# Second-layer probabilities turned by VectorE in 32x32 blocks and a bounce through DRAM, second queries stacked by GpSimd, row scatters issued apart

## What was changed

Of the second layer, TensorE's transposes go. VectorE turns each scaled tile in place in 32x32 blocks; SyncE sends it to a DRAM buffer in four transfers of 128 KB, whose contiguous pieces are 64 floats (256 bytes), and, when all four tiles of the unit are there, fetches it back in four transfers with 4 KB for each partition, so that the keys come to lie on the partitions. ScalarE takes the upper part from SBUF, and GpSimd the rest. The keys of the second layer's scores are read in an order that fits this. The last tile of each L unit is scaled by ScalarE instead of GpSimd, and the exponentials no longer wait for transposes there but for the rest of the tile whose buffer they take.

The three DMA copies that stack the queries of the second pair of heads become three GpSimd copies in the slot after their projection. The two scatters of a row of reciprocals are issued together, and the row is fetched by a step of its own, later in the queue's order. VectorE takes over the rest of y0 and O0 from GpSimd, part of the group statistics is made a slot apart, and the second half of the L values ("vb") moves from slot 30 to slot 32 of its picture.

```diff
...
-PRO_DO = {1: ["x0", "x1"], 3: ["q0"], 12: ["VS"], 23: ["y0"], 30: ["y1"], 33: ["O0"]}
+PRO_DO = {1: ["x0", "x1"], 3: ["q0"], 12: ["VS"], 14: ["q1"], 20: ["y0"], 27: ["y1"], 33: ["O0"]}
 NEXT_FILL = {0: "K0", 1: "Q0", 7: "Va", 9: "Vb", 11: "K1", 17: "Q1"}
-THIS_FILL = {15: "W0", 16: "W1", 24: "g0", 25: "g1", 27: "va", 30: "vb"}
+THIS_FILL = {15: "W0", 16: "W1", 24: "g0", 25: "g1", 27: "va", 32: "vb"}
 THIS_DO = {10: ["O1a"], 14: ["O1b"], 16: ["s0"], 17: ["s1"], 18: ["m0", "h0", "m1", "h1"]}
 END_FILL = {15: "W0", 16: "W1", 17: "G1", 19: "G2", 24: "g0", 25: "g1", 26: "va", 28: "vb"}
 END_DO = {2: ["O0"], 10: ["O1a"], 14: ["O1b"], 16: ["s0"], 17: ["s1"], 19: ["m0", "h0", "m1", "h1"]}
...
         for s in EARLY:
             slots[start + s].early = True
@@ -198,12 +198,19 @@
 
...
+        def turned_keys(u, jt):
+
+            return probs[:, buf(u, jt // 2), :].rearrange("p (a e s) -> p e a s", e=2, s=32)[:, jt % 2]
...
@@ -415,14 +430,6 @@
                 for k in (k_hh, k_ll):
                     copy(k[high, even, :].bitcast(F32), k[low, even, :].bitcast(F32), k_dup[pair])
 
-            def stack_q(n):
-
-                sp.wait_ge(lo_done, at("lo_done", ("Q1", n)))
-                copy(q_st[low, 3, :].bitcast(F32), q_st[high, 2, :].bitcast(F32), q_moved)
-                copy(q_st[high, 3, :].bitcast(F32), x_stage[high, :], q_moved)
-                sp.wait_ge(q_moved, ((n + 1) * Q_COPIES - 1) * 16)
-                copy(q_st[high, 2, :].bitcast(F32), x_stage[low, :], q_moved)
-
...
@@ -431,18 +438,36 @@
                 for cc in range(CC):
                     sp.dma_start(resid_of(n)[:, cc, :], x_t[n, cc]).then_inc(resid_loaded, 16)
 
-            def spread_row(u, reuse=None):
+            def send_row(u):
 
                 sp.wait_ge(rden_unit, at("rden_unit", u))
                 row, cols = rows[u[2]].rearrange("(t p) -> p t", p=P), u[2] * IT
                 sp.dma_start(row[:, 0:2], rden[:, cols:cols + 2], allow_slow_non_contiguous=True).then_inc(row_sent, 16)
+                sp.dma_start(row[:, 2:4], rden[:, cols + 2:cols + 4], allow_slow_non_contiguous=True).then_inc(row_sent, 16)
+
+            def spread_row(u, reuse=None):
+
+                sp.wait_ge(row_sent, 32 * at("rden_unit", u))
                 if reuse:
                     sp.wait_ge(S[reuse[0]], at(*reuse))
-                sp.dma_start(row[:, 2:4], rden[:, cols + 2:cols + 4], allow_slow_non_contiguous=True).then_inc(row_sent, 16)
-                sp.wait_ge(row_sent, 32 * at("rden_unit", u))
                 part = row_rows(u)
                 sp.dma_start(row_of(u)[part, :], rows[u[2]:u[2] + 1].to_broadcast([part.stop - part.start, HALF])
                              ).then_inc(row_back[u[2]], 16)
+
+            def send_tile(u, it):
+
+                sp.wait_ge(turned, at("turned", (u, it)))
+                for q in range(4):
+                    to = bounce[u[2], :, :, it, q, :].rearrange("a r x -> r a x")
+                    sp.dma_start(to, probs[32 * q:32 * q + 32, buf(u, it), :].rearrange("p (a x) -> p a x", x=64)
+                                 ).then_inc(sent[u[2]], 16)
+
+            def fetch_tiles(u):
+
+                sp.wait_ge(sent[u[2]], 4 * 16 * at(f"sent{u[2]}", (u, IT - 1)))
+                for j in range(IT):
+                    sp.dma_start(probs[:, buf(u, j), :], bounce[u[2]].rearrange("(b j) r t q x -> j b r (t q x)", b=4)[j]
+                                 ).then_inc(back[u[2]][j], 16)
 
             def store(u):
 
@@ -471,45 +496,76 @@
                              allow_slow_non_contiguous=True).then_inc(vec_loaded, 16)
 
             duplicate_k(0, 0)
...
-                stack_q(n + 1)
-                spread_row(("H", 1, 0, n + 1))
+                send_row(("H", 1, 0, n + 1))
                 if n < END - 1:
                     sp.wait_ge(split_lo, at("split_lo", ("h1", n)))
                     load_x(n + 2, 0)
+                spread_row(("H", 1, 0, n + 1))
+                send_row(("H", 1, 1, n + 1))
                 spread_row(("H", 1, 1, n + 1), reuse=("o_scaled", ("H", 0, 1, n + 1)))
+                send_row(("H", 2, 0, n + 1))
                 spread_row(("H", 2, 0, n + 1), reuse=("o_scaled", ("H", 1, 0, n + 1)))
                 if n < END - 1:
-                    sp.wait_ge(split_lo, at("split_lo", ("y0", n + 2)))
+                    for it in range(IT):
+                        send_tile(l1_units(n)[0], it)
+                    fetch_tiles(l1_units(n)[0])
+                    for it in range(IT):
+                        send_tile(l1_units(n)[1], it)
+                    sp.wait_ge(first_lo, at("first_lo", ("y0", n + 2)))
                     load_x(n + 2, 1)
+                    fetch_tiles(l1_units(n)[1])
                     store(l1_units(n)[0])
...
                         pe.wait_ge(exp_done, at("exp_done", old))
                 return ring[i % 2]
 
+            def in_blocks(a, cc, half):
+
+                return a[:, cc, :].rearrange("p (j b r) -> p b j r", j=JT, b=4)[:, 2 * half:2 * half + 2]
+
...
                         last = products(dst[:, keys], [
-                            (l[:, cc, q], r[:, cc, keys]) for cc in range(CC)
+                            (l[:, cc, q], in_blocks(r, cc, j)) for cc in range(CC)
                             for l, r in ((g_hi, a_h), (g_hi, a_l), (g_lo, a_h))])
                 last.then_inc(ring_full, 1)
...
                 if value_tile(s):
                     values(value_tile(s))
-                if sl.tile:
+                if sl.tile and sl.tile[0][0] == "H":
                     transposes(sl.tile)
                 if sl.stat and sl.stat[0] != "G2":
                     stat(sl.stat)
@@ -774,9 +830,12 @@
             def exponent(tile):
                 u, it = tile
                 act.wait_ge(max_done, at("max_done", tile))
-                if it == 0 and UNITS.index(u) >= 2:
-
-                    act.wait_ge(t_full, at("t_full", (UNITS[UNITS.index(u) - 2], JT - 1)))
+                old = UNITS[UNITS.index(u) - 2] if UNITS.index(u) >= 2 else None
+                if old and old[0] == "L":
+                    act.wait_ge(plo_done, at("plo_done", (old, 2 * it + 1)))
...
-                        i = at("t_full", (u, jt))
-                        act.wait_ge(t_full, i)
+                        i = at("thi_done", (u, jt))
+                        act.wait_ge(t_full, at("t_full", (u, jt)))
                         if i > 4:
                             act.wait_ge(pv_done, i - 4)
                         upper(pt_hi[:, jt % 4, :], tbank[jt % 2][:, :]).then_inc(thi_done, 1)
                 if not sl.early:
                     if softmax_tile(s):
                         exponent(softmax_tile(s))
+                    for tile in norm_tiles(s, True):
+                        b = buf(*tile)
+                        act.wait_ge(rden_done, at("rden_done", tile))
+                        upper(probs[:, b, :], probs[:, b, :], scale=rden[:, b:b + 1]).then_inc(norm_last, 1)
+                    if sl.tile and sl.tile[0][0] == "L":
+                        for u, jt in jts(sl.tile):
+
+                            i = at("thi_done", (u, jt))
+                            act.wait_ge(back[u[2]][jt // 2], 16 * at(f"back{u[2]}{jt // 2}", u))
+                            act.wait_ge(pv_done, i - 4)
+                            upper(pt_hi[:, jt % 4, :].rearrange("p (a s) -> p a s", s=32),
+                                  turned_keys(u, jt)).then_inc(thi_done, 1)
                     for key in sl.do:
...
+                if name in ("x0", "y0"):
                     dve.wait_ge(split_hi, at("split_hi", key))
-                    lower(chan_lo[:, 0, :], stage_of(name), chan_hi[:, 0, :]).then_inc(x0_lo, 1)
+                    lower(chan_lo[:, 0, :], stage_of(name), chan_hi[:, 0, :]).then_inc(first_lo, 1)
+                elif name == "O0":
+                    dve.wait_ge(split_hi, at("split_hi", key))
+                    hi, lo = og_of(n)
+                    lower(lo[:, 0, :], o_f[:, 0, :], hi[:, 0, :]).then_inc(attn_lo, 1)
                 elif name == "VS":
...
+            def turn(tile):
+
+                b = buf(*tile)
+                if tile[1] == IT - 1:
+                    dve.wait_ge(norm_last, at("norm_last", tile))
+                else:
+                    dve.wait_ge(norm_done, at("norm_done", tile))
+                nc.vector.transpose(probs[:, b, :], probs[:, b, :]).then_inc(turned, 1)
+
...
             for s, sl in enumerate(SLOTS):
+                for tile in norm_tiles(s - 1, True) if s else []:
+                    turn(tile)
                 if softmax_tile(s):
                     maximum(softmax_tile(s))
+                for name, n in SLOTS[s - 1].do if s else []:
+                    if name == "s1":
+                        spread_about_group(n)
                 for tile in norm_tiles(s, False):
                     reciprocal(tile)
                 if sl.early:
@@ -1072,24 +1162,27 @@
...
```

(134 more changed lines are left out.)

17 lines of the change are left out of this document (7 added, 10 removed).

## What the kernel has to compute

```python
# layer 0, with x of shape (16, 256, 32, 32)
xt = x.reshape(B, C, H * W).transpose(0, 2, 1)
qkv = (xt @ Wp.T + bp).reshape(B, -1, NUM_HEAD, 3 * D_K)
q, k, v = jnp.split(qkv, 3, axis=-1)
attn = softmax(einsum('bihd,bjhd->bijh', q, k) * D_K ** -0.5, axis=2)
res = einsum('bijh,bjhd->bihd', attn, v).reshape(B, -1, NUM_HEAD * D_K)
x = (res @ Wo.T + bo + xt).transpose(0, 2, 1).reshape(B, C, H, W)
# layer 1
h = group_norm(x, norm_w, norm_b)                    # 8 groups
q, k, v = split(einsum('oc,bchw->bohw', qkv_w, h), 3, axis=1)
attn = softmax(einsum('bnc,bcm->bnm', q, k) * C ** -0.5, axis=-1)
out = einsum('bnm,bmc->bnc', attn, v).transpose(0, 2, 1).reshape(B, C, H, W)
return x + einsum('oc,bchw->bohw', proj_w, out) + proj_b[None, :, None, None]
```

## The kernel as it stood

| | before |
|---|---|
| time, median of three runs | 2756.43 us (2755.94 to 2756.81) |
| the profiled execution: its time, its span | 2772.74 us, 2771.0 us |
| TensorE busy, weight loads busy | 2709.8 us (98%), 2268.3 us (82%) |
| VectorE, ScalarE, GpSimd busy | 1956.6, 1777.4, 801.2 us (71%, 64%, 29%) |
| DMA: moved, packets, of them under 512 B | 135.06 MB, 121,845, 79,664 |
| chain that ended last, by engine | TensorE 77%, VectorE 10%, DMA 6%, ScalarE 5% |

### Profiler output for the unedited kernel

How to read it: one execution, slowest core, us unless ns; L and a number is a source line. 1 busy time by engine, 2 the same in 40 slices (tenths; PEclk the granted TensorE clock), 3 DMA queues, 4 the chain that set the end, 5 groups by cost and what they waited for, 6 DMA issues and landing times.

```text
span 2771.0 us, 40996 instructions
## 1 busy us (share of the span) xinstructions
PE 2709.8 (98%) x15476; PEld 2268.3 (82%) x15476; DVE 1956.6 (71%) x2794; ACT 1777.4 (64%) x3083; POOL 801.2 (29%) x584
## 2 busy tenths in 40 slices
PE   6899999999999999999999999999999999999999
PEld 5788888888888888878888888888888878888887
DVE  4786776867768677675867768677686766867854
ACT  4775665756667576665766757566575665757743
POOL 1223133331323313223142232313333133231242
PEclk9999999999999999999999999999999999999999
DMA  3231222313122031220312213022131322303110
GB/s 79 55 77 22 60 52 48 64 23 70 35 65 51 20 77 28 65 52 18 77 28 67 50 35 73 22 60 52 48 65 23 69 35 48 67 20 77 22 27 24
DMA packets 121845, 135.06 MB, mean 49 GB/s; under 512 B 79664, under 2 KB 81712, under 8 KB 121648
## 3 DMA queue, kind: packets, MB, share of 16 engines
q1 hardware_dynamic: 121648, 132.44, 21.9%
HBM read 52.44 MB, written 17.04 MB: 25 GB/s over the span
## 4 chain that ended last, share of the span: by engine, by line
PE 77%; DVE 10%; DMA 6%; ACT 5%; issue 2%; SPq 1%; DVEq 0%; ACTq 0%
PE ring L520 42%; PE acc L520 13%; PE tbank L706 11%; PE acc L739 5%; PE acc L737 5%; DVE pt_lo L922 4%; DMA rden_rows<-rden 3%; DVE negmax L1046 2%; ACT pt_hi L772 1%; DMA q_st<-x_stage 1%; ACT probs L781 1%; ACT q_st L772 1%; DMA k_ll<-k_ll 1%; DVE o_f L1033 1%; DVE k_ll L925 1%
## 5 line engine op out<-in xcount | busy, mean ns | idle before, releaser
L772 ACT ACTIVATE pt_hi<-tbank 128x512 fp32r<-128x512 f32 x1280 | 702.7, 596 | 612.1 <-PE tbank L706 601.8
L922 DVE TENSOR_TENSOR pt_lo<-tbank,pt_hi 128x512 fp32r<-128x512 f32 x1280 | 820.6, 682 | 256.7 <-ACT pt_hi L772 255.8
L1046 DVE TENSOR_REDUCE negmax<-ring 128x1 f32<-128x1024 f32 x640 | 775.8, 1212 | 116.3 <-PE ring L520 115.6
L781 ACT ACTIVATE probs<-ring,negmax 128x1024 f32<-128x1024 f32 x640 | 716.7, 1120 | 111.8 <-DVE negmax L1046 104.7
L706 PEld LDWEIGHTS tbank<-ident_word,probs_word 128*128 128x128 f32 x5120 | 508.1, 139 | 127.3 <-DVE pt_lo L922 39.8
L706 PE MATMUL tbank<-ident_word,probs_word 128*128 128x128 f32 x5120 | 533.7, 245 | 17.0 <-DVE pt_lo L922 12.9
L520 PE MATMUL ring<-k_hh,q_st 128*128 128x512 f32 x1024 | 432.7, 423 | 21.4 <-DMA q_st<-x_stage 8.7
L520 PE MATMUL ring<-k_ll,q_st 128*128 128x512 f32 x1024 | 404.2, 395 | 0.0
L739 PE MATMUL acc<-pt_lo,v_st 128*128 128x512 f32 x1024 | 402.3, 393 | 0.0
L737 PE MATMUL acc<-pt_hi,v_st 128*128 128x512 f32 x1024 | 402.2, 393 | 0.0
L1129 POOL TENSOR_TENSOR probs<-probs,rden 128x1024 f32<-128x1024 f32 x128 | 242.6, 1896 | 443.6 <-DVE rden L1060 443.6
(11 more groups left out here) (173 smaller groups left out, 3852.9 us busy)
## 6 DMA issues: line engine op xcount, KB each, us to landing
k_hh<-k_hh SPq DMA_DIRECT2D x96, 256.0 KB, 3.6
k_ll<-k_ll SPq DMA_DIRECT2D x96, 256.0 KB, 4.5
x_stage<-in_x_dram SPq DMA_DIRECT2D x31, 512.0 KB, 4.4
resid<-in_x_dram SPq DMA_DIRECT2D x30, 512.0 KB, 6.3
out_dram<-resid SPq DMA_DIRECT2D x60, 256.0 KB, 2.7
q_st<-x_stage SPq DMA_DIRECT2D x32, 256.0 KB, 4.0
rden_row<-rden_rows SPq DMA_DIRECT2D x64, 128.0 KB, 4.0
rden_rows<-rden SPq DMA_DIRECT2D x256, 1.0 KB
```

What stands on the lines that cost most here:

```text
L772: return nc.scalar.activation(dst, src, ACT.Identity, **kw)
L781: nc.scalar.activation(probs[:, b, :], ring[ring_buffer(tile)][:, :], ACT.Exp, bias=negmax[:, b:b + 1], accum_out=den[:, b:b + 1]).then_in ...
L922: return nc.vector.tensor_tensor(dst, src, hi.bitcast(F32), ALU.subtract)
L1046: nc.vector.tensor_reduce(negmax[:, b:b + 1], ring[ring_buffer(tile)][:, :], axis=AX.X, op=ALU.max, negate=True).then_inc(max_done, 1)
```

## A guess before measuring

TensorE was taken to bound the second-layer stretch, at 4.35 us a tile; 79 us of transposes plus 9 us of copies, less 30 and 12 us of stalls, gave 46 us less, 2710 us, range 2640 to 2815.

## Timing with the edit

Change in run time: +13.9%.

The changed kernel takes 3139.46 us (median of three runs, 3134.39 to 3140.35) against 2756.43 us: a ratio of 1.1385, 95% interval 1.1369 to 1.1401, or 383 us more, 24 us for each of the 16 pictures.

The account below looks back on a forecast made before the run.

Parts of the forecast that it names:

- a gain of 88 us: Whole run: 79 us from transposes taken off TensorE plus 9 us from query copies moved to GpSimd, before stalls.
- 42 us of stalls: TensorE, second layer: 2 us in each of 15 pictures, 30 us, plus 12 us for the last picture.
- the price of the fetch: Second-layer round trip: the fetch takes 4.4 us, within a latency of 14 to 18 us.
- how much of the latency is hidden: Last score to first value product: four slots and one projection cover TensorE; ScalarE's earlier wait stalls 0 to 6 us a picture.
- The 12 us for the last picture: Last picture's second layer: 12 us, most of one latency, as no first-layer work hides it.
- a unit's last send: Second-layer round trip: 512 KB in 2,048 pieces takes 4.4 us at best, 8.9 us at worst.
- The fear that pieces of 256 bytes drain slowly: Sends: pieces drain like the scatter's, so ScalarE waits 10 us a picture, giving about 2830 us.
- Removing the transposes: TensorE, second layer: 8 tiles a picture, 16 pictures, 0.62 us each, 79 us less.
- Another 9 us: Stacking of second queries: GpSimd copies remove at most the 8.7 us that score products waited on the DMA queue's.
- The rival that was named: Sends: 256-byte pieces drain slowly, ScalarE waits 10 us a picture, about 2830 us; chance of slower overall 0.30.

## Looking back

### Why the prediction was wrong

The forecast was 2710 us: a gain of 88 us, most of it from transposes that TensorE no longer makes, against 42 us of stalls. The kernel took 3139.46 us.

**The main cause** is the fetch of the turned tiles. Its DRAM side was written as 4 groups of 32 rows, and it used a quarter of what the 16 DMA engines have, as if four carried it: while almost nothing else moved, the queue used 25.3% of the engines' time, and tiles of 512 KB landed 4.98 us apart, 20 us for the four of a unit. The same fetch issued in parts of 32 rows each used 88% and took the kernel from 3139.46 to 2892.52 us; on two groups at a time it used 12.8%, tiles landed 9.98 us apart, and the kernel took 3785.86 us in its one run. With the fetches left out, and the sends kept, the kernel took 2742.33 us: the fetch in all cost 397 us, 247 of them through its few engines. The Trainium skill, "DMA: Bandwidth & Descriptors", section "Why a DMA increments its semaphore by 16 and not by 1", says that a transfer runs on the largest number up to 16 that divides the slowest dimension of both its sides. These runs agree: 4, 2 and 32 as that dimension gave shares of 25.3%, 12.8% and 88%.

**The step that failed: the price of the fetch.** The prediction took 4.4 us for it, the landing of a 512 KB load of a picture with 128 rows on both sides, and counted one such fetch of the four. It came to 9.4 us to the first tile in a first unit, and the second unit's tiles came one by one, 4.98 us apart, slower than TensorE uses them (3.63 us a tile with sends and fetches left out). A transfer of the same size is no price for another that splits its rows otherwise.

**The step after it failed too: how much of the latency is hidden.** The prediction said that the time from a unit's last score to its first fetched tile, 14 to 18 us, is covered for TensorE, and that only ScalarE, which meets the wait two slots earlier with the eviction of vb (the projection that makes the second half of the second layer's values) and the next exponential behind it, stalls TensorE by 0 to 6 us a picture, 2 us taken. That was right in kind and far too small. In the changed kernel TensorE waited 114.0 us for vb's eviction, 150.9 us for the upper parts of fetched tiles and 58.3 us for exponentials, some 20 us a picture. And with the fetch spread over the engines that time was 15.3 us, inside the forecast, and these three waits still came to some 8 us a picture and the kernel to 2892.52 us, 150 us more than without the fetches. Moving vb ahead of the wait there gave some 40 us (2892.52 to 2852.95, ratios 1.0504 and 1.0340 to the kernel before). The 12 us for the last picture were too few as well: TensorE's waits in the last 183 us came to 61 us.

**Not counted: the clock.** TensorE was busy throughout from 1378 to 1394 us, at a granted clock of 1.00. At 1398.70 us it fell idle for 8.39 us before its next scores, and the granted clock fell. Three of its matmuls, of one shape, one before the pause and two after it:

```profile
1395.25 0.40 PE L576 MATMUL ring<-chan_hi,og_lo 128*128 128x512 f32 x1
...
1407.09 0.80 PE L576 MATMUL ring<-chan_hi,og_hi 128*128 128x512 f32 x1 [8.39 <-DVE v_lo L993]
...
1408.12 0.63 PE L576 MATMUL ring<-chan_hi,og_lo 128*128 128x512 f32 x1
```

Busy times of TensorE, its weight loads, VectorE, ScalarE and GpSimd (instructions), then granted clock, DMA share and GB/s, in three stretches of the changed kernel:

```profile
1394.00:1404.00 10.00, 4.71 (x24) 3.60 (x23) 1.25 (x1) 0.28 (x1) 0.45 (x1) 0.87 0.21 71
1404.00:1424.00 20.00, 15.23 (x57) 12.12 (x57) 12.55 (x13) 10.30 (x17) 12.57 (x9) 0.81 0.53 147
1424.00:1446.00 22.00, 14.45 (x50) 11.21 (x51) 3.77 (x4) 7.86 (x14) 9.76 (x7) 0.77 0.45 146
```

A mean of 0.77 means that part of the stretch ran at 1.2 GHz instead of 2.4. TensorE is busy for 2740.8 us in the changed kernel and for 2648.5 us without the fetches, with the same 14,452 matmuls, 92 us more: that part of the 397 us is longer work, not waiting, and the lower clock is the only reason for it that the trace shows.

**The send was priced in the right range, and is cheap.** The prediction took 4.4 to 8.9 us for a unit's last send. It landed 5.4 us after its tile was turned (1388.86 to 1394.28 us), 2.64 us after its last issue. The fear that pieces of 256 bytes drain slowly did not come true: sends with no fetch behind them added 15 us to the kernel with neither sends nor fetches (2727.72 to 2742.33). Beside the fetch on four engines it was otherwise: a send issued at 1396.87 us took 15.1 us to land.

**The gain was over-counted.** Removing the transposes was to give 79 us. With the whole round trip through DRAM left out the kernel took 2727.72 us, and with the second layer's transposes back on TensorE, and the turning and its split undone, 2751.74 us: 24 us. TensorE was busy for 69 us less (2632.4 instead of 2701.0 us), but idle for 43 us more (90.9 instead of 47.7). The tile did shrink from 4.35 to 3.63 us, but TensorE then waited 1.42 us for an exponential and 0.60 us for VectorE's addition in a picture's stretch, its scores with keys read out of order took 2.90 us instead of 2.83, and in the whole run it waited 27.2 us for exponentials instead of 3.3. Another 9 us were to come from the queries that GpSimd now stacks in place of the DMA queue, and they did not show in the time either: with the turning undone the rest of the change measured 0.9995 of the kernel before (0.9985 to 1.0004).

**The rival that was named** made the sends the danger and put 10 us of waiting on a picture. The time ended on that side, beyond its 2830 us, but through the fetch.

**Open:** with the fetch spread and vb ahead of the wait some 110 us are left over the kernel without fetches. The traces show 70 us of them as waits of TensorE, most for parts of fetched tiles, and 36 us as longer busy time. Why the spread fetch moves only 213 GB/s, and whether another order of the queue or of ScalarE's work would hide the rest, was not run.

### What to carry to other kernels

Price a DMA by the shape that it names on both sides, not by its bytes: if the outermost count is 4, look in the trace whether a quarter of the engines is busy, and cut it, as here with 32, so that a multiple of 16 stands outside. Before you put a round trip through memory in place of work on the bound engine (the one that sets the pace), look at what stands behind the wait on each engine that goes in order: here one projection there cost some 40 us. Work that is taken off the bound engine need not be worth its duration, as other engines' chains can set the pace (here 24 us of 79); leaving the new part out, as was done here with the round trip, shows that floor in one run.

### What the runs showed of the hardware

Four engines' share moved 512 KB in 4.98 us and two engines' in 9.98 us, about 26 GB/s for each engine (an estimate: 524,288 bytes over 4.98 us and 4, over 9.98 us and 2). It does not carry to 16: the spread fetch moved 213 GB/s at a share of 88%, 13 GB/s for each. Sends of 64 MB in 256-byte pieces (512 of 128 KB) added only 15 us to the kernel's time where no fetch followed them. GpSimd's subtraction of a 128x512 part from SBUF took 1.28 us, and VectorE's turning of 128x1024 in 32x32 blocks 1.24 us, about a maximum over the same tile (1.21 us).
